# Flamingo cross-attention and routed FFN on one core: the key blocks of the shared-memory attention built from a dense copy by three engines

### What does this kernel compute?

```python
qp = jnp.einsum('bld,ed->ble', q, Wq)
scores = jnp.einsum('bld,bmd->blm', qp, kv)
idx = jnp.argmax(scores, axis=-1)
mem = jnp.take_along_axis(kv, idx[..., None], axis=1)
mkv = jnp.einsum('bld,ed->ble', mem, Wkv)
mk, mv = jnp.split(mkv, 2, axis=-1)
logits = jnp.einsum('bhld,bmd->bhlm', qh, mk) * scale
attn = jax.nn.softmax(logits, axis=-1)
out = jnp.einsum('bhlm,bmd->bhld', attn, mv)
...
x = x + jnp.tanh(g_xattn[0]) * _L0_xattn_ref(_layernorm(x), ctx, Wq, Wkv, Wc)
x = x + jnp.tanh(g_ffn[0]) * _L0_ffn_ref(_layernorm(x), ...)
```

### What does the change do?

Keys of a tile are first written by one DVE operation of 128 partitions into a dense buffer (`k_dense`, in memory that later holds probabilities), and copied from there into their blocks: blocks 0 and 1 by DVE, block 2 by ACT, block 3 by POOL. The same is done with the differences (`kd_dense`). ACT zeroes `k_blk` with one activation of scale 0 over 128 x 1536 elements, before its first copy of a tile, instead of POOL's memset. The value products of all tiles are issued together, behind the tiles and before the product of the differences, and DVE weights them with two operations for all tiles. The number of fillers stays. PE waits for seven semaphores instead of three before the opening. ACT copies block 2 of a tile one iteration late (`key_block(t - 2)`), of the last tile behind the rounding of the differences.

```diff
+            k_dense = kv_flat[:, 0:TOK]
+            kd_dense = kv_flat[:, TOK:TOK + HALF]
...
-            pool.memset(kd_blk[:].bitcast(F32), 0.0)
+            link(pool.memset(kd_blk[:].bitcast(F32), 0.0))
...
-                    if t == 2:
-                        pool.memset(k_blk[:].bitcast(F32)[:, :, 0:T * P], 0.0).then_inc(s_kz, 1)
+                r = slice(3 * RS, 4 * RS)
+                pool.wait_ge(s_kz, 1)
+                for j in range(min(T, 4)):
+                    pool.wait_ge(s_mem[j], 16 * -(-(T - j) // 4))
+                for t in range(T):
+                    c = slice(t * P, (t + 1) * P)
+                    pool.wait_ge(s_kdn, t + 1)
+                    pool.tensor_copy(k_blk[r, 3, c], k_dense[r, c]).then_inc(s_kb_pool, 1)
+                    pool.wait_ge(s_kb_pool, t + 1)
+                pool.wait_ge(s_kdd, 1)
+                pool.tensor_copy(kd_blk[r, 3, 0:T * P // 2], kd_dense[r, 0:T * P // 2]).then_inc(s_kdb_pool, 1)
+                pool.wait_ge(s_kdb_pool, 1)
...
+                act.wait_ge(s_rows, 1)
+                act.activation(k_blk[:, :, 0:T * P], id_row[:, 0:T * P].unsqueeze(1).broadcast_to([P, GH, T * P]),
+                               ACT.Identity, scale=0.0).then_inc(s_kz, 1)
+                block2 = slice(2 * RS, 3 * RS)
+
+                def key_block(t):
+                    c = slice(t * P, (t + 1) * P)
+                    act.wait_ge(s_kdn, t + 1)
+                    act.copy(k_blk[block2, 2, c], k_dense[block2, c]).then_inc(s_kb_act, 1)
...
                         if t >= 3:
-                            act.wait_ge(s_kb, t - 2)
+                            act.wait_ge(s_kdn, t - 2)
...
+                    if t >= 2:
+                        key_block(t - 2)
                 act.wait_ge(s_kdp, 1)
                 act.activation(kd_a[:, 0:T * P // 2], ...).then_inc(s_kda, 1)
+                key_block(T - 1)
+                act.wait_ge(s_kdd, 1)
+                act.copy(kd_blk[block2, 2, 0:T * P // 2], kd_dense[block2, 0:T * P // 2]).then_inc(s_kdb_act, 1)
...
-                    for j in range(GH):
+                    dve.scalar_tensor_tensor(out=k_dense[:, c], in0=ps[:, b:b + P], scalar=k_low[:, 0:1],
+                                             in1=k_a[:, t % 2, :].bitcast(F32), op0=ALU.mult, op1=ALU.add
+                                             ).then_inc(s_kdn, 1)
+                    dve.wait_ge(s_kdn, t + 1)
+                    for j in range(2):
                         r = slice(RS * j, RS * (j + 1))
-                        dve.scalar_tensor_tensor(out=k_blk[r, j, c], in0=ps[r, b:b + P], ...)
-                    dve.tensor_copy(v_ext[:, t, DH:DH + 1], weight_v[:, t:t + 1])
-                    dve.tensor_scalar(v_ext[:, t, 0:DH], ps[:, bv:bv + DH], weight_v[:, t:t + 1], None, ALU.mult
-                                      ).then_inc(s_kb, 1)
-
-                dve.wait_ge(s_kdp, 1)
+                        last = dve.tensor_copy(k_blk[r, j, c], k_dense[r, c])
+                    last.then_inc(s_kb, 1)
+
+                dve.wait_ge(s_vp, 1)
+                dve.tensor_copy(v_ext[:, 0:T, DH], weight_v[:, 0:T])
+                dve.tensor_tensor(v_ext[:, 0:T, 0:DH], ps[...], weight_v[...], ALU.mult).then_inc(s_vx, 1)
                 dve.wait_ge(s_kda, 1)
-                for j in range(GH):
+                dve.scalar_tensor_tensor(out=kd_dense[:, 0:hk], in0=ps[:, 0:hk], ...).then_inc(s_kdd, 1)
+                dve.wait_ge(s_kdd, 1)
+                for j in range(2):
                     r = slice(RS * j, RS * (j + 1))
-                    last = dve.scalar_tensor_tensor(out=kd_blk[r, j, 0:hk], in0=ps[r, 0:hk], ...)
+                    last = dve.tensor_copy(kd_blk[r, j, 0:hk], kd_dense[r, 0:hk])
                 last.then_inc(s_kdb, 1)
...
                         if k >= 2:
-                            pe.wait_ge(s_kb, k - 1)
+                            pe.wait_ge(s_kdn, k - 1)
...
-                        pe.matmul(ps[:, b:b + P], wk_rep..., memT[:, k * P:(k + 1) * P], start=True, stop=True)
-                        pe.matmul(ps[:, bv:bv + DH], memT[:, k * P:(k + 1) * P], consts[:, C_WKV + DH:C_WKV + 2 * DH],
+                        pe.matmul(ps[:, b:b + P], wk_rep..., memT[:, k * P:(k + 1) * P],
                                   start=True, stop=True).then_inc(s_mkv, 1)
                         keep_clock(6, 2, all_b)
+                for k in range(T):
+                    bv = 4 * HALF + k * DH
+                    last = pe.matmul(ps[:, bv:bv + DH], memT[:, k * P:(k + 1) * P], consts[:, C_WKV + DH:C_WKV + 2 * DH],
+                                     start=True, stop=True)
+                last.then_inc(s_vp, 1)
...
-                pe.wait_ge(s_kb, T)
-                pe.wait_ge(s_kdb, 1)
+                for ready in (s_kb, s_kb_act, s_kb_pool):
+                    pe.wait_ge(ready, T)
+                for ready in (s_kdb, s_kdb_act, s_kdb_pool):
+                    pe.wait_ge(ready, 1)
+                pe.wait_ge(s_vx, 1)
```

More of the change, by code:

```diff
@@ L281, in program @@
         s_mT = sem("mem_transposed"); s_mTs = sem("memT_copied"); s_mkv = sem("mkv_product")
-        s_ka = sem("keys_rounded"); s_kb = sem("mkv_ready"); s_md = sem("memT_differences"); s_kdp = sem("key_differences_product"); s_kda = sem("key_differences_rounded"); s_kdb = sem("key_difference_blocks"); s_p1d = sem("rises_product"); s_p1r = sem("rises_ready")
+        s_ka = sem("keys_rounded"); s_kb = sem("key_blocks01_ready"); s_kdn = sem("keys_dense"); s_kb_act = sem("key_block2_ready"); s_kb_pool = sem("key_block3_ready"); s_kdd = sem("key_differences_dense"); s_kdb_act = sem("key_difference_block2"); s_kdb_pool = sem("key_difference_block3"); s_vp = sem("values_product"); s_vx = sem("weighted_values_ready"); s_md = sem("memT_differences"); s_kdp = sem("key_differences_product"); s_kda = sem("key_differences_rounded"); s_kdb = sem("key_difference_blocks"); s_p1d = sem("rises_product"); s_p1r = sem("rises_ready")
         s_p1 = sem("logits_for_max_ready"); s_p1u = sem("logits_for_max_used")
@@ L722, in attention_act @@
             def attention_act(T):
+                act.wait_ge(s_rows, 1)
[6 more added lines that the diff above has]
+                    act.copy(k_blk[block2, 2, c], k_dense[block2, c]).then_inc(s_kb_act, 1)
+                act.wait_ge(s_kz, 1)
                 for t in range(T + 1):
@@ L1022, in attention_dve @@
                     dve.wait_ge(s_ka, t + 1)
-                    c, b, bv = slice(t * P, (t + 1) * P), (2 + t % 2) * HALF, (4 + t % 2) * HALF
-                    for j in range(GH):
-                        r = slice(RS * j, RS * (j + 1))
-                        dve.scalar_tensor_tensor(out=k_blk[r, j, c], in0=ps[r, b:b + P], scalar=k_low[r, 0:1],
-                                                 in1=k_a[r, t % 2, :].bitcast(F32), op0=ALU.mult, op1=ALU.add)
-                    dve.tensor_copy(v_ext[:, t, DH:DH + 1], weight_v[:, t:t + 1])
@@ L1029, in attention_dve @@
-                    dve.tensor_scalar(v_ext[:, t, 0:DH], ps[:, bv:bv + DH], weight_v[:, t:t + 1], None, ALU.mult
-                                      ).then_inc(s_kb, 1)
-                dve.wait_ge(s_kdp, 1)
+                    c, b = slice(t * P, (t + 1) * P), (2 + t % 2) * HALF
+                    dve.scalar_tensor_tensor(out=k_dense[:, c], in0=ps[:, b:b + P], scalar=k_low[:, 0:1],
+                                             in1=k_a[:, t % 2, :].bitcast(F32), op0=ALU.mult, op1=ALU.add
+                                             ).then_inc(s_kdn, 1)
@@ new lines, in attention_dve @@
+                    dve.wait_ge(s_kdn, t + 1)
+                    for j in range(2):
+                        r = slice(RS * j, RS * (j + 1))
+                        last = dve.tensor_copy(k_blk[r, j, c], k_dense[r, c])
+                    last.then_inc(s_kb, 1)
+                dve.wait_ge(s_vp, 1)
+                dve.tensor_copy(v_ext[:, 0:T, DH], weight_v[:, 0:T])
+                dve.tensor_tensor(v_ext[:, 0:T, 0:DH], ps[:, 4 * HALF:4 * HALF + T * DH].rearrange("p (t d) -> p t d", t=T),
+                                  weight_v[:, 0:T].unsqueeze(2).broadcast_to([P, T, DH]), ALU.mult).then_inc(s_vx, 1)
@@ L1033, in attention_dve @@
                 dve.wait_ge(s_kda, 1)
-                for j in range(GH):
+                dve.scalar_tensor_tensor(out=kd_dense[:, 0:hk], in0=ps[:, 0:hk], scalar=k_low[:, 0:1],
+                                         in1=kd_a[:, 0:hk].bitcast(F32), op0=ALU.mult, op1=ALU.add).then_inc(s_kdd, 1)
+                dve.wait_ge(s_kdd, 1)
+                for j in range(2):
                     r = slice(RS * j, RS * (j + 1))
-                    last = dve.scalar_tensor_tensor(out=kd_blk[r, j, 0:hk], in0=ps[r, 0:hk], scalar=k_low[r, 0:1],
-                                                    in1=kd_a[r, 0:hk].bitcast(F32), op0=ALU.mult, op1=ALU.add)
+                    last = dve.tensor_copy(kd_blk[r, j, 0:hk], kd_dense[r, 0:hk])
@@ L1404, in attention_pe @@
```

(8 more changed lines are left out.)

### Where does the old version spend its time?

The page is one execution under the profiler, slowest core; times in us unless marked ns, Lnnn a source line. Parts: engine busy times, 40 slices in busy tenths (PEclk is TensorE's granted clock), DMA queues, the critical chain, the costliest instruction groups (busy, mean ns, idle before and its releaser), DMA issues.

```text
span 335.2 us, 5309 instructions
## 1 busy us (share of the span) xinstructions
PE 292.4 (87%) x1781; PEld 215.2 (64%) x1781; DVE 193.3 (58%) x694; ACT 153.2 (46%) x328; POOL 78.9 (24%) x162
## 2 busy tenths in 40 slices
PE   5899979999977669869999898898989997878993
PEld 2688979999966224548677666564434433357993
DVE  4584546777887789888787868320111206725343
ACT  1665535544542002657676657686414220045640
POOL 3873135546544431000000001000014000244100
PEclk9999999999997995998999999999999999899999
DMA  7822554656110000029090000100001000011002
GB/s 226 272 99 101 178 197 155 209 191 209 54 31 1 16 17 11 1 66 347 7 252 0 6 0 3 36 2 2 0 3 37 0 0 2 5 42 21 13 2 64
DMA packets 18459, 24.09 MB, mean 72 GB/s; under 512 B 2120, under 2 KB 14986, under 8 KB 18426
## 3 DMA queue, kind: packets, MB, share of 16 engines
q1 hardware_dynamic: 16836, 20.39, 18.1%
q0 software_dynamic: 1184, 3.14, 3.9%
q10 hardware_dynamic: 406, 0.16, 0.2%
HBM read 12.62 MB, written 10.93 MB: 70 GB/s over the span
## 4 chain that ended last, share of the span: by engine, by line
PE 58%; DVE 18%; DMA 8%; issue 7%; POOL 4%; ACT 4%; POOLq 0%; DVEq 0%; ACTq 0%
PE ps L1383 8%; PE ps L1432 7%; PE ps L1486 6%; PE ps L1464 4%; PE ps L1331 4%; PE ps L1333 4%; PE ps L1332 4%; DVE mx L1059 3%; PE ps L1604 3%; PE ps L1610 3%; PE ps L1633 2%; PE ps L1378 2%; DVE kv_nat L1050 2%; DMA m_rows<-kv_nat 2%; DMA pair<-in_ctx_dram,at 2%
## 5 line engine op out<-in xcount | busy, mean ns | idle before, releaser
L909 DVE CUSTOM_DVE_ANT_0 kv_nat<-ps,gain 128x400 f32<-128x400 f32 (+1 forms) x64 | 36.3, 573 | 21.7 <-PE ps L1333 19.0
L1331 PE MATMUL ps<-shared,q_hi 128*128 128x400 f32 (+1 forms) x128 | 46.8, 366 | 1.9 <-DVE best L909 1.2
L685 ACT ACTIVATE gain<-ps 128x400 f32<-128x400 f32 (+1 forms) x64 | 32.3, 505 | 32.1 <-PE ps L1333 31.8
L1059 DVE TENSOR_REDUCE mx<-ps 128x1 f32<-128x384 f32 x84 | 41.0, 547 | 9.9 <-PE ps L1464 9.8
L1333 PE MATMUL ps<-shared,q_lo 128*128 128x400 f32 (+1 forms) x128 | 44.9, 351 | 0.0
L1332 PE MATMUL ps<-shared,q_hi 128*128 128x400 f32 (+1 forms) x128 | 44.7, 349 | 0.0
L775 ACT ACTIVATE kv_nat<-ps 128x512 f32<-128x512 f32 x72 | 39.5, 601 | 9.4 <-PE ps L1486 8.4
L1486 PE MATMUL ps<-q_rows,k_blk 128*128 128x256 f32 x192 | 40.8, 305 | 2.6 <-DVE mx L1050 1.7
L1486 PEld LDWEIGHTS ps<-q_rows,k_blk 128*128 128x128 f32 x192 | 32.5, 196 | 8.0 <-issue 2.9
L597 POOL TENSOR_TENSOR rstd<-var_eps,minus_half 128x4 f32<-128x4 f32 x2 | 2.1, 1032 | 121.9 <-DVE var_eps L1090 121.9
L1464 PE MATMUL ps<-k_blk,q_rows 128*128 128x384 f32 x84 | 28.9, 373 | 1.5 <-DVE mx L1059 1.4
(11 more groups left out here) (291 smaller groups left out, 511.0 us busy)
## 6 DMA issues: line engine op xcount, KB each, us to landing
m_rows<-kv_nat SPq DMA_DIRECT2D x48, 201.0 KB, 2.1
kv_nat<-in_ctx_dram SPq DMA_DIRECT2D x5, 640.0 KB, 9.2
ew_sb<-in_L_ffn_eW_dram SPq DMA_DIRECT2D x1, 2048.0 KB, 10.5
rw_sb<-in_L_ffn_rW_dram SPq DMA_DIRECT2D x1, 1024.0 KB, 5.4
x_sb<-in_x_dram SPq DMA_DIRECT2D x2, 256.0 KB, 3.7
xn_rows<-xn SPq DMA_DIRECT2D x2, 256.0 KB, 2.3
out_dram<-fin SPq DMA_DIRECT2D x4, 128.0 KB, 1.8
rw_sb<-in_L_ffn_rW_dram SPq DMA_DIRECT2D x1, 256.0 KB, 2.7
```

The lines of the kernel that those rows point to most:

```text
L685: act.activation(gain[:, m % 3, 0:end - start], ps[:, b:b + end - start], ACT.Relu).then_inc(s_rl, 1)
L909: dve.tensor_tensor_reduce(out=m_all[b2][:, start:end], in0=ps[:, b:b + end - start], in1=gain[:, m % 3, 0:end - start], scale=1.0, scalar ...
L1059: dve.tensor_reduce(to, sc, AX.X, ALU.max).then_inc(s_p1u, 1)
L1331: pe.matmul(o, q_h, hi, start=True, stop=False)
```

### What were the times without the change?

| what | us |
|---|---|
| three executions, median (lowest to highest) | 336.8 (336.49 to 337.82) |
| the profiled execution, its own time | 337.3 |
| span of the profiled execution | 335.2 |
| PE busy in it | 292.4 |
| DVE busy | 193.3 |
| ACT busy | 153.2 |
| POOL busy | 78.9 |
| mean granted TensorE clock, share of full speed | 0.974 |

### What was expected?

DVE's and PE's queues were taken to end together; after DVE's gain PE's queue and the clock decide. Between +0.15 (late rise) and -1.35 (early) the middle, -0.6 from 336.8, gave 336.2 us, own range 335.4 to 337.1, wide 334.7 to 338.3.

### Faster or slower?

Faster: a run takes 0.66% less time than it did.

The changed kernel is faster by 0.7%: median 334.31 us (331.81 to 338.13, 20 runs) against 336.64 us (334.44 to 340.5, 20 runs) before, ratio 0.9934 with a 95% interval of 0.9912 to 0.9957. That is a gain of 2.2 us (1.4 to 3.0 by the interval). The medians are of all executions; the ratio leaves out the one of each kernel that was over 1.5% above its fastest. The profiled execution of the changed kernel took 335.67 us with a span of 333.9.

The account below looks back on a forecast made before the run.

Parts of the forecast that it names:

- The main step: Stage before the opening: DVE's and PE's queues end together, DVE leaves the bound, the clock decides; +0.15 to -1.35 us.
- rival 1: Stage before the opening: DVE was the bound after all, where the clock stays high; gain 2.1, 334.7 us; chance 0.15.
- DVE's sum: DVE's key, value and difference operations in the stage: 4.5 us with waits instead of some 7.2, gaining 2.7.
- PE's sum: PE's queue behind the third turn: value products in one row, net +0.57 us at half clock (+0.2 to +1.0).
- the early case: Stage before the opening: clock rises about 130.3, PE free at 132.95, data ready at 133.05; 1.35 us earlier.
- the late case: Stage before the opening: clock rises at 133.6 as in the profile, PE free at 134.55; +0.15 us.
- The seven waits: PE before the opening: free while fillers cover them; otherwise some 0.05 us for each of four new ones, 0.2.
- ACT's zeroing: ACT zeroing before its tile copies: 1.5 us (0.5 to 2.0) while ACT is idle, cost 0.
- POOL's copy: POOL's copy of the 32 x 192 differences: taken as 0.4 us, between 0.17 and 0.93.
- rival 3: End of the stage: POOL is last, its copy slow or held up by DVE's; +0.8, 337.6 us; chance 0.08.
- The sentence on the exclusion: Difference copies: DVE's two-port copies and GpSimd block each other fully; data ready at 134.6, sum within 0.1 us.
- Rival 2: Stage and opening: the clock rises later, all seven fillers at half clock; +1.5, 338.3 us; chance 0.11.

Follow-up runs that it names:

- the second repeat: Changed kernel traced again with nothing altered, where the clock stayed low for 6.8 us; stage 7.08 us from the third turn.
- after_warm_dve_copies: Changed kernel with fillers added to keep full clock, and all four copies of each block on DVE; stage 5.77 us against 4.81 without that move.

### Why was the prediction wrong?

**The main step.** "So two queues end together ... Shortening one alone can bring nothing", then "DVE gains 2.7 us and leaves the bound", and from these "What decides is the clock". The two did end together in the profile, at 134.29 and 134.38, but they were not equals. DVE's chain has the same length at either clock, 7.33, 7.32 and 7.33 in three traces; PE's queue reaches that length only when nearly all of it runs at half clock. So in the kernel before DVE sets the start in every trace, and PE's queue can only join it. I costed the kernel before in one state of the clock only and the changed one in two, set the likeliest time to the middle of these, and gave the DVE bound (rival 1) 0.15, tied to a clock that stays high. It doesn't need that: with 3.4 us of low clock the stage was 5.40 and 5.38, a gain of 1.9 that is close to the 2.1 of rival 1. Nor did the chain through DVE leave the bound, but in the second repeat: in the profile of the changed kernel PE stood idle 0.32 before the opening, with two fillers 1.40, both times ended by DVE's last copy. The forecast of a faster kernel came true, but not by the way it gave, an earlier return of the clock: with a clock of 1.00 in both kernels the stage gains more, 2.5 us. Rows 2, gapless from the first key, spoke for DVE, and the spread of the runs before was named in the text as a sign that the clock's moment differs, but the conclusion wasn't drawn.

**DVE's sum.** 4.5 us predicted; the operations of the profile add up to 4.15 (three dense 1.05, six copies 1.41, subtraction 0.36, values 0.33 from 131.60 to 131.93, differences 1.00). Copies at 0.25 and 0.28 measured 0.21 to 0.26 and 0.25 to 0.31. The sum was good; what was drawn from it wasn't.

**PE's sum.** The value products in a row measured 0.58 at full and 1.14 at half clock for 0.6 and 1.20, which was right. Its two cases came out as stages of 7.48 and 5.98 (the data of the second, summed again from its own terms, are ready 0.1 earlier); measured were 7.08 and 5.40. The falls of the clock lay otherwise: in the profile it came back 2.0 us behind the third turn where the early case had 3.2, so the values started 2.41 after the turn instead of 3.2; in the late case the third key product stood 1.25 behind the turn instead of 1.71, since the clock fell only 0.4 after the turn.

**Rival 1's stage** was put at 5.2 (132.3 less 127.07) and measured 4.81; its total, 334.7, lies 0.4 above the result.

**The waits.** "The seven waits run while the fillers do, and cost nothing while that cover is there; without it ... 0.2". The cover was gone in the profile, and the new order of waits gave 0.17.

**ACT's zeroing** took 1.48 for 1.5 and held up nothing. **POOL's copy** took 0.37 for 0.4; rival 3 is out. The sentence on the exclusion of DVE's copies and GpSimd (the Trainium skill, "SBUF — State Buffer", "Who interferes with whom") doesn't show as full blocking here: the copies of the differences ran from 132.58 to 133.16 on DVE and from 132.68 to 133.05 on POOL, and DVE's two cost 0.58 beside it against 0.52 for a pair where POOL copies nothing (four in 1.05 us, after_warm_dve_copies). The trace doesn't name the mode in which DVE copies, and spans on POOL are rough. One of the four places fits the exclusion: POOL's copy of the third tile started at 131.53, 0.44 behind the dense write and as DVE's pair ended, the other three 0.13 to 0.16 behind it. It held up nothing.

**Rival 2**, a clock that comes back late, is what happened in the second repeat: the rise came 7.3 us behind the third turn, with all seven fillers at half clock. The prediction had PE free 8.3 us behind the turn then (135.4 less 127.07), 1.0 later than before; the stage measured 7.08, 0.25 shorter than before. The third key product and the values stood earlier, for the clock fell later, and the opening did not wait for the end of the last filler.

**Behind the stage** the gain passed on in the two profiles: from the opening to the end the span had 200.80 before and 200.43 after. In all traces this remainder lies between 200.3 and 203.3, so that one pair alone wouldn't show it; the totals of 20 executions fit, with 1.4 to 3.0 us for a stage gain of 1.9, or 1.7 from the gather's issue.

### What carries over to other kernels?

When two queues end within a tenth of each other, ask of each how long it is in the other state of whatever varies between executions, for both kernels alike: the queue that keeps its length is the one to shorten, and the one that stretches with the clock decides only where it is longer still. Here it could be padding and, once DVE's chain was short, the bound (7.08). Matmuls issued only to hold the clock are the first suspect for padding, and removing them is a one-line test. Where runs scatter, measure a stage from its own starting event in the trace; here a shorter stage was clear in one pair of traces at full clock, and its gain of 2 us in 336 needed 20 runs in the totals.

### What was not expected of the hardware?

The length of the low stretch differs between executions of one kernel: 3.4 us in the first profile of the changed kernel, 6.8 in its third, with the same instructions. In the kernel before, PE was busy 3.21 of 3.40 us in the first part of the low stretch and the clock stayed down for as long again. I had this in the rows, but not that it would turn a gain of 1.9 us into 0.25.

A wait on a semaphore that is already met took 0.05 us on PE's queue in most records, so the order of seven waits for one start is worth thought (0.17 us here).

The third gather landed later in every variant of the changed kernel: its tile was turned 2.76 to 3.04 us after the issue (3.45 where ACT was held up), against 2.59 to 2.65 in all variants of the kernel before. The profile's own time from issue to landing says the same, at most 2.7 to 3.0 us against 2.6. It is there without POOL's copies (2.8) and, in another variant, without ACT's zeroing (2.9), and not in the kernel before with the values last (2.6). So none of these alone causes it; the cause wasn't found. It takes 0.1 to 0.4 us off the stage's gain, which is why the table has the second measure.
